# Audio tower kernel: value projection moved to channel layout, first loads rearranged

### Which function is being tuned?

```python
# token stage
h = gelu(x @ W1 + b1); h = gelu(h @ W2 + b2)           # 128 -> 512 -> 512
imp = sigmoid(h @ W3 + b3) + TEMP                      # pooled by overlaps of its cumulative sum
# attention, 8 heads of 64; xp is the normed input with two zero steps ahead
def _proj(xp, w1, wd):
    y = jnp.einsum('ed,bdn->ben', w1, xp)              # 128 -> 512
    return wd[None, :, 0:1] * y[..., :-2] + wd[None, :, 1:2] * y[..., 1:-1] + wd[None, :, 2:3] * y[..., 2:]
q, k, v = (_split_heads(_proj(xp, w, wd), b, n) for ...)
sim = q @ k^T + alibi bias, causal; out = softmax(sim) @ v; out @ wout.T
# feed-forward: top-k of a gate over 16 experts, plus a shared expert
```

### What was edited?

Values are projected like queries and keys: three matmuls for each 128 channels, in channel layout, one tap on ScalarE, two on VectorE, then three transposes back to token layout and a ScalarE copy to V. The steps stand at odd h. The premultiplied weights and their GpSimd instructions are gone. At the start, x[0] comes in two halves, W1 and W2 are issued from ScalarE's queue, W2 is split in halves by output columns, and a small Gelu runs ahead of the first real one.

```diff
@@ -101,7 +101,7 @@
         vd = sbm("vd", [128, DC, 3])
         WQKT = sbm("WQKT", [128, 2, 2, D], F32R)
-        WVT = sbm("WVT", [128, 2, 3, D], F32R)
+        WVT = sbm("WVT", [128, 2, D], F32R)
         WOT = sbm("WOT", [128, DC, 128])
         gate = sbm("gate", [128, E])
         SW1 = sbm("SW1", [128, D])
@@ -124,11 +124,10 @@
-        at = [0, DC * D, DC * D + 3 * D, DC * D + 6 * D, DC * D + 7 * D]
+        at = [0, DC * D, DC * D + 3 * D, DC * D + 4 * D]
         W2 = tTall[:, at[0]:at[1]].rearrange("p (k n) -> p k n", n=D)
         wraw = tTall[:, at[1]:at[2]].rearrange("p (n m d) -> p n m d", n=3, m=DC)
-        wvtap = tTall[:, at[2]:at[3]].rearrange("p (n m d) -> p n m d", n=3, m=DC)
-        woraw = tTall[:, at[3]:at[4]]
+        woraw = tTall[:, at[2]:at[3]]
         out_rows = out.rearrange("b n c -> (b n) c")
@@ -161,11 +160,16 @@
             h1 = sb_("h1", [128, DC, NE])
             h1hl = sb_("h1hl", [128, 2, 2, DC, NE], F32R)
             h2 = sb_("h2", [128, 2, DC, N])
+            warm = sb_("warm", [128, 4])
             zsb = sb_("zsb", [128, N])
             s_w = sem("s_tok_weights")
             s_w2 = sem("s_other_weights")
             s_wf = sem("s_first_weights")
+            s_wb = sem("s_first_bias")
+            s_xf = sem("s_first_half_x_loaded")
+            s_w2l = sem("s_W2_loaded")
+            s_warm = sem("s_gelu_table_warm")
             s_ws = sem("s_weights_split")
             s_setup = sem("s_split_setup_steps")
             s_hs = sem("s_h1_split")
@@ -190,15 +194,14 @@
             s_cp = sem("s_cs_in_psum")
             block = one.enter_context(nc.Block())
-            TOK_W, OTHER_W = 4, 14
+            TOK_W, OTHER_W = 3, 14
             L1_BANKS = (2, 3, 7, 2)
             @block.sync
             def _(sp):
-                sp.dma_start(X[:, 0], x[0].rearrange("(k p) c -> p k c", p=PT_)).then_inc(s_x[0], 16)
-                sp.dma_start(W1, tW1).then_inc(s_wf, 16)
-                sp.dma_start(b1c[:], tb1.rearrange("(m p) -> p m", p=128)).then_inc(s_wf, 16)
-                sp.dma_start(W2, tW2.rearrange("(k p) n -> p k n", p=128)).then_inc(s_w, 16)
+                sp.dma_start(X[:, 0, 0:3], x[0, 0:N].rearrange("(k p) c -> p k c", p=PT_)).then_inc(s_xf, 16)
+                sp.dma_start(b1c[:], tb1.rearrange("(m p) -> p m", p=128)).then_inc(s_wb, 16)
+                sp.dma_start(X[:, 0, 3:6], x[0, N:T].rearrange("(k p) c -> p k c", p=PT_)).then_inc(s_x[0], 16)
                 sp.dma_start(b2c[:], tb2.rearrange("(m p) -> p m", p=128)).then_inc(s_w, 16)
                 sp.dma_start(w3c[:], tW3.rearrange("(m p) o -> p (m o)", p=128)).then_inc(s_w, 16)
                 sp.dma_start(b3c[:], tb3.rearrange("(o n) -> o n", o=1).broadcast_to([B, 1])).then_inc(s_w, 16)
@@ -267,10 +270,6 @@
                 pool.wait_ge(s_w2, 16 * OTHER_W)
                 nc.gpsimd.tensor_scalar(qkd[:, 0], qkd[:, 0], -(DH ** -0.5), None, ALU.mult).then_inc(s_prep, 1)
-                for a in range(3):
-                    for m in range(DC):
-                        nc.gpsimd.tensor_scalar(wvtap[:, a, m], wraw[:, 2, m], vd[:, m, a:a + 1], None,
-                                                ALU.mult).then_inc(s_prep, 1)
             @block.tensor
             def _(pe):
@@ -307,13 +306,13 @@
                 pe.wait_ge(s_id, 1)
-                pe.wait_ge(s_x[0], 16)
+                pe.wait_ge(s_xf, 16)
                 for k in range(3):
                     last = nc.tensor.transpose(bank[0][:, k * PT_:(k + 1) * PT_], X[:, 0, k], ident[:PT_, :PT_])
                 last.then_inc(s_xp, 1)
                 pe.wait_ge(s_ws, 1)
                 layer1(0, 0)
-                pe.wait_ge(s_w3, 1)
+                pe.wait_ge(s_x[0], 16)
                 pe.wait_ge(s_ws, 2)
                 def two_batches(i):
@@ -334,6 +333,9 @@
                             layer3(i - 1)
                         layer2(g, p, (0, 1))
                         layer1(g + 1, 1 - p)
+                        if isinstance(g, int) and g == 0:
+                            pe.wait_ge(s_ws, 3)
+                            pe.wait_ge(s_w3, 1)
                         layer2(g, p, (2, 3))
                 two_batches(0)
@@ -371,7 +373,11 @@
                         nc.scalar.activation(h2[:, p, m], bank[4 + m % 2][:, :N], ACT.Gelu,
                                              bias=b2c[:, m:m + 1]).then_inc(s_g2, 1)
-                act.wait_ge(s_wf, 32)
+                act.dma_start(W1, tW1).then_inc(s_wf, 16)
+                act.dma_start(W2, tW2.rearrange("(k p) n -> p k n", p=128)).then_inc(s_w2l, 16)
+                act.wait_ge(s_setup, 1)
+                nc.scalar.activation(warm[:], zsb[:, 0:4], ACT.Gelu).then_inc(s_warm, 1)
+                act.wait_ge(s_wb, 16)
                 gelu1(0, 0)
                 act.wait_ge(s_w, 16 * TOK_W)
@@ -414,17 +420,24 @@
                 dve.wait_ge(s_setup, 1)
                 nc.vector.tensor_copy(xThl[:, :, :, N], zsb[:, 0:4].rearrange("p (a b) -> p a b", a=2)
                                       ).then_inc(s_setup, 1)
-                dve.wait_ge(s_wf, 32)
+                dve.wait_ge(s_wf, 16)
                 nc.vector.tensor_copy(W1hl[:, 0], W1).then_inc(s_setup, 1)
                 dve.wait_ge(s_setup, 3)
                 nc.vector.tensor_tensor(W1hl[:, 1], W1, W1hl[:, 0], ALU.subtract).then_inc(s_ws, 1)
                 split_x(0, 0)
+                def split_w2(n):
+                    half = slice(n * D // 2, (n + 1) * D // 2)
+                    nc.vector.tensor_copy(W2hl[:, 0, :, half], W2[:, :, half]).then_inc(s_setup, 1)
+                    dve.wait_ge(s_setup, 4 + n)
+                    nc.vector.tensor_tensor(W2hl[:, 1, :, half], W2[:, :, half], W2hl[:, 0, :, half],
+                                            ALU.subtract).then_inc(s_ws, 1)
+                dve.wait_ge(s_w2l, 16)
+                split_w2(0)
+                split_h(0, 0)
                 dve.wait_ge(s_w, 16 * TOK_W)
                 nc.vector.memset(ones_k[:], 1.0).then_inc(s_w3, 1)
-                nc.vector.tensor_copy(W2hl[:, 0], W2).then_inc(s_setup, 1)
-                dve.wait_ge(s_setup, 4)
-                nc.vector.tensor_tensor(W2hl[:, 1], W2, W2hl[:, 0], ALU.subtract).then_inc(s_ws, 1)
-                split_h(0, 0)
                 def weigh(g, s, i):
                     p = s % 2
@@ -450,6 +463,8 @@
                     for s in range(4):
                         g, p = 4 * i + s, s % 2
                         split_x(g + 1, 1 - p)
+                        if isinstance(g, int) and g == 0:
+                            split_w2(1)
                         if not isinstance(g, int) or g > 0:
                             weigh(g - 1, (s - 1) % 4, i if s else i - 1)
                         if s == 2 and not (isinstance(i, int) and i == 0):
@@ -515,8 +530,9 @@
             xnT = sb_("xnT", [128, N])
             xnThl = sb_("xnThl", [128, 2, 2, XE], F32R)
             xzero = sb_("xzero", [128, 2, 2, 2])
-            tap0 = sb_("tap0", [128, 2, N])
-            tap1 = sb_("tap1", [128, 2, N])
+            tap0 = sb_("tap0", [128, 3, N])
+            tap1 = sb_("tap1", [128, 3, N])
+            VT = sb_("VT", [128, N])
             QK = sb_("QK", [128, 2, DC, N])
             V = sb_("V", [PT_, 2, NT, D])
             P = sb_("P", [PT_, 4, PW])
@@ -554,6 +570,10 @@
             s_t1 = sem("s_tap1_ready")
             s_qk = sem("s_qk_ready")
             s_vp = sem("s_v_in_psum")
+            s_vt0 = sem("s_v_tap0_ready")
+            s_vt1 = sem("s_v_tap1_ready")
+            s_vt = sem("s_vT_ready")
+            s_vtp = sem("s_vT_transposed_in_psum")
             s_v = sem("s_v_ready")
             s_sp = sem("s_scores_in_psum")
             s_s = sem("s_scores_ready")
@@ -587,7 +607,7 @@
             split_weights = [(wraw[:, n], WQKT[:, :, n]) for n in range(2)]
-            split_weights += [(wvtap[:, a], WVT[:, :, a]) for a in range(3)]
+            split_weights += [(wraw[:, 2], WVT)]
             block = two.enter_context(nc.Block())
@@ -628,6 +648,11 @@
             def pair_before(b, c, back):
                 return b + (c - back) // 4, (c - back) % 4
+            def value_step(b, h):
+                p = projection_step(b, h)
+                return (b, 3) if p == 1 else (b + 1, (p - 3) // 2) if p < HEADS else (-1, 0)
             PARTS = ((2,), (1, 0))
             ORDER = ((2, 0), (2, 1)), ((1, 0), (0, 0), (1, 1), (0, 1))
@@ -671,7 +696,7 @@
                     n, r = 4 * b + c, c % 2
                     pe.wait_ge(s_pt0, 2 * n + 2)
                     pe.wait_ge(s_pt1, 2 * n + 2)
-                    pe.wait_ge(s_v, 3 * b + 3)
+                    pe.wait_ge(s_v, n + 1)
                     wait(pe, s_o, n)
                     for j in range(NT):
                         half, at, w = min(j, 1), (j // 2) * 2 * PT_, N - j * PT_
@@ -685,13 +710,12 @@
                 def project_qk(m, c, u):
                     pe.wait_ge(s_xt, m + 1)
```

(71 more changed lines are left out.)

### Where does the old version spend its time?

How to read it: one execution, slowest core, us unless ns; L and a number is a source line. 1 busy time by engine, 2 the same in 40 slices (tenths; PEclk the granted TensorE clock), 3 DMA queues, 4 the chain that set the end, 5 groups by cost and what they waited for, 6 DMA issues and landing times. The chain is left out here.

```text
span 1446.8 us, 24135 instructions
## 1 busy us (share of the span) xinstructions
PE 1247.3 (86%) x7905; PEld 1040.0 (72%) x7905; DVE 826.9 (57%) x2488; ACT 694.1 (48%) x1759; POOL 410.3 (28%) x391
## 2 busy tenths in 40 slices
PE   6999999999558999999999999999976993656663
PEld 5999999999546777777777777777754882445552
DVE  4556556555446676767777777766644667212111
ACT  2433433433337666777776767777742430111111
POOL 7000000000253322323333322321005001388885
PEclk9999999999779999999999999999997996787877
DMA  4000000000000000000000000000001111144442
GB/s 115 22 12 21 21 11 21 21 11 21 24 21 12 1 23 24 24 24 23 18 17 16 23 24 24 24 13 12 15 13 26 34 36 45 34 87 85 85 86 39
DMA packets 93664, 43.76 MB, mean 30 GB/s; under 512 B 31199, under 2 KB 89896, under 8 KB 93576
## 3 DMA queue, kind: packets, MB, share of 16 engines
q1 hardware_dynamic: 69768, 35.96, 9.1%
q0 software_dynamic: 23808, 6.69, 3.6%
HBM read 29.37 MB, written 10.03 MB: 27 GB/s over the span
## 5 line engine op out<-in xcount | busy, mean ns | idle before, releaser
L294 PE MATMUL bank<-h1hl,W2hl 128*128 128x376 f32 x1536 | 277.8, 336 | 3.0 <-DVE h1hl L409 3.0
L294 PEld LDWEIGHTS bank<-h1hl,W2hl 128*128 128x128 f32 x1536 | 263.4, 190 | 7.5 <-ACT h L371 4.3
L808 ACT ACTIVATE P<-P,nmax 125x375 f32<-125x375 f32 (+2 forms) x384 | 188.5, 498 | 3.7 <-DVE nmax L953 3.5
L953 DVE CUSTOM_DVE_ANT_0 P<-bank,nbias 125x375 f32<-125x375 f32 (+2 forms) x384 | 139.4, 412 | 66.0 <-PE bank L646 65.7
L371 ACT ACTIVATE h<-bank,b2c 128x375 f32<-128x375 f32 x128 | 73.6, 575 | 212.9 <-PE bank L294 198.7
L818 ACT COPY PT<-bank 128x500 f32<-128x500 f32 (+1 forms) x256 | 127.0, 547 | 55.8 <-PE bank L665 35.9
L921 POOL TENSOR_SCALAR cellmax<-grid,csb 125x375 f32<-125x375 f32 x96 | 120.9, 1268 | 44.5 <-DVE overlap L1019 44.2
L1599 ACT ACTIVATE hE<-bank,EB 128x375 f32<-128x375 f32 x64 | 36.7, 573 | 198.9 <-PE bank L1574 196.3
L646 PE MATMUL bank<-QK 64*125 64x375 f32 (+2 forms) x768 | 115.5, 405 | 4.2 <-DVE nmax L953 4.2
L826 ACT ACTIVATE tap<-bank,qkd 128x375 f32<-128x375 f32 x128 | 70.9, 574 | 97.5 <-PE bank L700 97.3
L659 PE MATMUL bank<-ident,P 125*128 125x125 f32 x768 | 113.7, 275 | 3.9 <-ACT P L808 3.9
(11 more groups left out here) (196 smaller groups left out, 2261.1 us busy)
## 6 DMA issues: line engine op xcount, KB each, us to landing
X<-in_x_dram SPq DMA_DIRECT2D x34, 375.0 KB
EW<-in_L_ffn_w_dram SPq DMA_DIRECT2D x32, 256.0 KB
token_table<-row SPq DMA_DIRECT2D x16, 210.9 KB
tTall<-tT SPq DMA_DIRECT2D x16, 187.5 KB, 2.4
out_dram<-oS SPq DMA_DIRECT2D x16, 187.5 KB
tTall<-in_L_tok_W_dram SPq DMA_DIRECT2D x1, 1024.0 KB, 6.5
EB<-in_L_ffn_b_dram SPq DMA_DIRECT2D x16, 62.5 KB
tok<-token_table,ids POOLq DMA_INDIRECT x48
```

Source lines behind the costliest of these rows:

```text
L294: last = nc.tensor.matmul(bank[4 + m % 2][:, :NE], W2hl[:, a, k, m * 128:(m + 1) * 128], h1hl[:, p, b, k], start=(k == 0 and n == 0), stop ...
L808: nc.scalar.activation(P[:, 2 * r + q, SEG[i]:SEG[i] + w], P[:, 2 * r + q, SEG[i]:SEG[i] + w], ACT.Exp, bias=nmax[:, 2 * r + q, i:i + 1], ...
L953: nc.vector.tensor_tensor_reduce(out=P[:, 2 * r + q, SEG[i]:SEG[i] + w], in0=bS[q][:PT_, at:at + w], in1=nbias[:, 2 * c + q, (2 - i) * PT_ ...
```

### What were the times without the change?

| what | value |
|---|---|
| time before, median of 3 runs | 1448.16 us |
| time of the profiled execution | 1448.52 us |
| its span | 1446.8 us |
| PE busy | 1247.3 us (86%) |
| DVE, ACT, POOL busy | 826.9, 694.1, 410.3 us |
| importance network | from 0 to about 368 us |
| attention stage | from 382 us on |
| one batch of the attention stage, from the first score matmul (800.59) to that of the next batch (841.40) | 40.8 us |
| start: table load of ScalarE, at 12.15 us | 1.28 us |
| start: split of W2 on DVE (two instructions, from 12.09 to 16.09 us) | 4.0 us |
| start: first matmul of the second layer (L294) | at 19.79 us |

### What was predicted before the run?

The prediction took TensorE's work to bound the attention stage, at about 40.8 us a batch. From 1448 us it took 29 for that stage and 5 for the start: 1414 us, 8 in 10 between 1392 and 1440.

### What happened to the run time?

Run time went down by 1.6%.

The changed kernel took 1424.6 us, the median of four runs (1422.74 to 1427.62), beside 1447.64 us for the kernel before (one of its four runs took 2439.62 us, a slow run that has no part in the ratio; the other three took 1447.1 to 1448.16). The ratio is 0.9838 with a 95% interval of 0.9826 to 0.985: faster by 1.6%, clear of noise, and within 2%.

The account below looks back on a forecast made before the run.

Parts of the forecast that it names:

- What bounds the stage: Attention stage: TensorE, busy 519.05 of 540 us at full clock, sets the pace at about 40.8 us a batch.
- TensorE's saving: Attention stage: value groups fall from 6.75 to 4.0 us a batch, saving about 2.8 us, 44 us over 16.
- What the other engines charge: Attention stage: VectorE gains 4.8 us a batch, ScalarE 2.6; resulting TensorE waits take back 1.0 us a batch.
- The batches at the ends: Attention stage: 1.8 us saved a batch, taken over 16 batches as 29 us in all.
- The wait for the value copy: Attention stage, halves of a batch without pooling and output projection: TensorE already waited 0.57 us; such waits were expected.
- The start: Before the first second-layer matmul: table load and half the weight split leave the way, first weights come earlier; 5 us once.
- The weights' preparation: Weight preparation: the extra saving there lies behind pooling and is worth nothing.
- The other side: Attention stage: value taps hold one PSUM bank; over 4.5 us more waiting a batch and lower clock give near 1480 us.
- the other likely case: Whole kernel: time within 2% of the kernel before, chance 0.37.

Follow-up runs that it names:

- value part alone: The kernel before with only the new value projection, taps and transposes, its start as before: 1427.21 us, ratio 0.9856.
- start alone: The kernel before with only the halves of x, the two queues, the halves of W2 and the early Gelu, old values: 1443.43 us, ratio 0.9973.

### Why was the prediction right in direction and nearly in size?

**The main cause.** The kernel became faster because the value projection takes TensorE 2.9 us a batch less (27 matmuls of 512 columns became 12 of 378 columns and 12 transposes), and TensorE's program sets the pace of the attention stage. About half of this, 1.5 us a batch, reached the time; 1.4 us went into new waits. What shows it: with the value part alone the kernel took 1427.2 us, 20.4 of the 23.0 us gained; and with the new value projection done twice, 12 matmuls of 378 columns more a batch on TensorE and nothing else changed, it took 1457.2 us, 32.6 us more, which is 2.0 us for each of 16 batches.

**What bounds the stage.** The prediction said that TensorE sets the pace at 40.8 us a batch. Right: by the test above, and by the two kernels in which a value tap was taken from ScalarE or from VectorE. They left those engines 23 and 27 us less busy in a stretch of 490 us and gained only 8.5 and 6.5 us in the whole kernel.

**TensorE's saving.** Forecast 2.8 us a batch, with 4.0 us for the new groups; the trace has 3.8 us for the new ones and 2.9 saved. Right. The transposes were put at no more than 0.54 us for three and take 0.35. The Trainium skill, "TensorE: Matmul & The Clock Gate", Part 4 (PE-mode transpose), says that such a transpose lands in PSUM and needs a copy after it, and names VectorE for the copy; the trace agrees on the copy, which ScalarE does here, 0.48 us each, four a batch.

**What the other engines charge.** Forecast: 4.8 us more on VectorE and 2.6 on ScalarE a batch, 33.4 and 31.5 us in all, and from this fullness waits that take back 1.0 us, most of it in steps 4 to 7. The added work is there: over 490 us VectorE was busy 416.87 us instead of 352.05 and ScalarE 390.62 instead of 351.50, which is 33.5 and 31.4 us of a batch of 39.33. But this is the step that was off, in its size and in its reason. What was taken back is 1.4 us a batch. And fullness is not shown as the reason. With one tap of the values taken from ScalarE or one from VectorE, the batch took 38.98 and 38.97 us, the same, though the one has 23 us less on ScalarE and the other 27 us less on VectorE; either way only 0.35 us came back. With the softmax sums' reciprocals moved ahead in VectorE's program, and not one instruction less, the batch fell by as much, 0.36 us: the waits of TensorE for them went from 8.6 to 0.5 us in 490, and waits of 12.6 us for the bank behind the key taps came up instead. So the order of VectorE's fixed program is worth 0.36 us and the way to the freed bank 0.35. The two were not tried together, and that the other 0.7 us lie in order and banks too is argued from the traces, not shown by a run.

What the traces show is this. The old value matmuls were cover, in the fixed program of eight steps a batch: while TensorE did 2.25 us of them, VectorE came to its reciprocals and taps. Each pair of steps, compared with the TensorE work that it lost or gained, gave back this much (all in us):

| steps | TensorE's work | time of the pair | given back | where the traces show it |
|---|---|---|---|---|
| 0, 1 | +0.92 | +1.27 | 0.35 | 0.24 in the projection of queries and keys (1.35 us to the next work instead of 1.11), one bank of which is free only when VectorE, behind the value taps, has read the gate's scores; 0.12 ahead of the value transposes, which need the last key tap |
| 2, 3 | -1.31 | -1.19 | 0.1 | left open |
| 4, 5 | -1.30 | -0.81 | 0.5 | the wait for the widened reciprocals: 1.13 us from the transposes of the probabilities to those of the reciprocals, about 0.64 where nothing waits |
| 6, 7 | -1.22 | -0.80 | 0.4 | behind the projection: 1.32 and 1.00 us to the two kinds of transposes, before 1.13 and 0.64; the wait ahead of the projection is shorter than it was |

The place was forecast mostly right: 0.9 of the 1.4 us lie in steps 4 to 7.

**The batches at the ends.** The prediction multiplied one middle batch by 16. In the two profiled executions the stage gained 20.9 us (25.1 less 4.25) and not 16 times 1.53, which is 24.5. Batches 0 and 1 (counted from 0) gave 1.2 us together and the last three 2.7, where five middle batches give 7.6. The first pair of steps of batch 0 even took 3.65 us longer, at a granted clock of 0.66 instead of 0.86. About 2.6 us of that come from TensorE's work running longer at the lower clock: 0.8 in the scores (1.61 us beside 0.84), 0.9 in the projection (2.17 beside 1.30), 0.75 in the value groups (1.71 beside 0.96) and 0.2 in pooling. The other 1.0 is the value work that now stands in this pair. The kernel with the value part alone has the same long pair (16.35 us, clock 0.56) and the one with the start alone does not (12.61 us, 0.86), so it comes with the value part; what in it lowers the clock was not tested.

**Where the 10.6 us are.** The forecast was 1414 us and the median 1424.6. The stage was to give 29 us. The larger give-back, set against the slightly larger saving, leaves 1.53 us a batch instead of 1.8, about 4 us over 16; the ends and the one slow copy take another 3.6. About 1 us lies in the start. The last 2 us are the difference between the two profiled executions (25.1 us apart) and the medians (23.0), inside the spread of 2 to 5 us.

**The wait for the value copy.** The prediction read the 0.57 us before a projection as a sign of such waits. It vanished with the copy out of that bank, and 0.36 us for the last value tap stands in its place, in the same bank. In this the change won 0.21 us.

**The start.** Forecast 5 us; the start alone gave 4.2 us (1443.4 beside 1447.6 us). The size is near, and partly by luck, as one term of it is wrong and another was worth more than it seemed. The prediction counted the 1.28 us of the Gelu's table load and half the 4 us split of W2 as on the way, and the first weights' earlier arrival without a size. The Trainium skill, "ScalarE activation tables: per-element evaluation and per-set limits", section "What a function is on this engine", has 1283 ns for such a load; the trace agrees with 1.28. What the way is shows in the timelines of the start, first of the kernel before (its split of W2 follows at 12.09 us):

```profile
12.08 0.09 DVE L423 MEMSET ones_k<- 128x32 f32 x1 [1.44 <-DMA b3c<-in_L_tok_b_dram]
```

then of the changed kernel:

```profile
1.76 1.28 ACT L379 ACT_TABLE_LOAD   x1 [1.76 <-PEq L1719]
...
10.00 1.02 DVE L431 CAST W2hl<-tTall 128x1024 fp32r<-128x1024 f32 x1 [1.80 <-DMA tTall<-in_L_tok_W_dram]
...
10.60 0.57 ACT L364 ACTIVATE h<-bank,b1c 128x376 f32<-128x376 f32 x1 [0.30 <-PE bank L282]
...
11.05 1.39 DVE L433 TENSOR_TENSOR W2hl<-tTall,W2hl 128x1024 fp32r<-128x1024 f32 x1
...
12.36 0.84 DVE L413 CAST h1hl<-h 128x752 fp32r<-128x752 f32 x1
...
16.14 5.93 PE L293 MATMUL bank<-h1hl,W2hl 128*128 128x376 f32 x24 [2.69 <-DVE h1hl L415]
```

and in that of the kernel with the start alone:

```profile
10.02 0.73 DVE L436 CAST W2hl<-tTall 128x1024 fp32r<-128x1024 f32 x1 [2.27 <-DMA tTall<-in_L_tok_W_dram]
10.15 0.57 ACT L369 ACTIVATE h<-bank,b1c 128x376 f32<-128x376 f32 x1 [0.30 <-PE bank L287]
...
10.79 1.23 DVE L438 TENSOR_TENSOR W2hl<-tTall,W2hl 128x1024 fp32r<-128x1024 f32 x1
...
11.93 0.85 DVE L418 CAST h1hl<-h 128x752 fp32r<-128x752 f32 x1
```

The second layer's input can be split (the first cast is at 12.36 us) only behind the first half of W2's split, since both stand in VectorE's program. That half begins when W2 has landed, at 10.00 us, and ends at 12.44. The two Gelus that the cast needs are ready at 11.17. With a table load of 1.28 us ahead of the first, which begins at 9.72, they would be ready at about 12.1 (four of them take 2.22 us in a row in the kernel before), still ahead of the split's end. In the kernel with the start alone everything up to the Gelus came 0.45 us earlier, and W2's split still began at 10.02, as W2 landed no sooner; it took 2.0 instead of 2.4 us, and the cast followed its end, at 11.93. In the kernel before, the split began at 12.09, though W2 had landed about 6.5 us after its issue at 3.96: it stood behind a wait for the last of the small loads (b3c). So what decides the start is that the split begins 2.1 us earlier, with W2's own landing, and that it is halved, which takes 1.6 us off its 4.0; together these are the 3.65 us at the first second-layer matmul. The early table load brings nothing beside them. That is argued from these rows; a kernel without the early Gelu was not run.

**The weights' preparation.** Forecast as worth nothing, and it is close to that: from the beginning of the attention stage to its first scores it took 52.0 us before and 51.3 after. No run tells how much of the 0.7 us is the preparation.

**Clock and chances.** The other side was a fall of the clock in new gaps, near 1480 us. The granted clock from 540 to 1030 us is 1.00 before and after; it fell further than before just ahead of batch 0 and in it, and cost about 2.6 us in that batch's first pair of steps. The prediction gave 0.56 to faster by over 2%; at 1.6% the other likely case, within 2%, came true. Only the kernel with the value projection twice ended slower, at 1457.2 us, and at full clock too.

### What carries over to other kernels?

Work taken from the engine that sets the pace is worth its length only as far as nothing was hidden behind it. Ask of each removed piece which results became ready while it ran; here 1.4 of 2.9 us a batch were such cover. Two kernels that each take an equal piece from another engine help to tell load from order: when both leave the same time, look at the order of the fixed programs and at the banks passed between them before the busy shares. When waits are cured by reordering, count the pair that pays for it: 0.9 us gained in two pairs of steps cost 0.55 in the two others. And do not multiply a middle batch by all batches: here the first pair of steps of the first batch ran at a lower clock and alone became 3.65 us longer.

### What was not expected of the hardware?

Three transposes of 128 by 125 fp32 elements take TensorE 0.35 us to the next work, against 0.60 us for three matmuls of 378 columns. The busy time of a group hides this: their rows say 0.59 and 0.76 us, as the ends of pipelined matmuls overlap the work that follows. A sum of such rows would have put the new groups at 5.4 us a batch instead of 3.8.
